# Resnorm graph network: a shorter last group of gathered edge rows, and three layers left out of the repeated fetches

**Profile.** One profiled execution on the slowest core, in us unless ns is written; L12 is line 12 of the kernel. 1 busy time (PEld: TensorE's weight loads), 2 busy tenths in 40 slices (PEclk: granted clock), 3 DMA queues, 4 the chain that ended last, 5 costly groups with the idle time before them and its releaser, 6 DMA issues.

```text
span 3819.0 us, 15632 instructions
## 1 busy us (share of the span) xinstructions
PE 358.7 (9%) x2106; PEld 322.4 (8%) x2106; DVE 2200.8 (58%) x3971; ACT 109.0 (3%) x209; POOL 2876.0 (75%) x2687
## 2 busy tenths in 40 slices
PE   1100000000100000000000000000000000444445
PEld 1000000000000000000000000000000000444445
DVE  9888889979701043356556984007531250576778
ACT  0000000000000000000000000010100000000111
POOL 7777777776767777777777887777777777777771
PEclk9999999999999999999999999999999998676676
DMA  1222121129122156334332111022111102455453
GB/s 29 31 38 28 26 33 22 22 47 39 23 33 46 26 130 122 61 100 116 100 112 89 28 32 34 11 34 68 34 38 44 41 26 64 106 137 137 119 132 103
DMA packets 446100, 235.01 MB, mean 62 GB/s; under 512 B 332104, under 2 KB 403967, under 8 KB 444840
## 3 DMA queue, kind: packets, MB, share of 16 engines
q1 hardware_dynamic: 268094, 95.48, 12.6%
q0 software_dynamic: 87328, 74.02, 11.3%
q10 hardware_dynamic: 90570, 64.49, 7.2%
HBM read 126.98 MB, written 110.93 MB: 62 GB/s over the span
## 4 chain that ended last, share of the span: by engine, by line
POOL 50%; issue 16%; DVE 3%; POOLq 1%; DMA 1%; PE 0%; SPq 0%; DVEq 0%
POOL arena L867 18%; POOL arena L857 10%; POOL arena L929 10%; POOL x_d L880 9%; POOL arena L875 3%; DVE arena L2009 1%; DVE arena L2006 1%; POOLq L867 0%; DMA tab_d<-arena 0%; PE ps_all L1132 0%; POOLq L857 0%; POOLq L929 0%; DMA rec_d<-arena 0%; POOLq L880 0%; DMA arena<-tab_d,arena 0%
## 5 line engine op out<-in xcount | busy, mean ns | idle before, releaser
L798 POOL DMA_INDIRECT arena<-in_x_dram,arena x784 | 819.6, 1045 | 261.9 <-issue 255.7
L867 POOL DMA_INDIRECT arena<-tab_d,arena x639 | 691.1, 1081 | 194.9 <-issue 194.9
L857 POOL DMA_INDIRECT arena<-rec_d,e_idx x429 | 471.5, 1099 | 151.6 <-issue 134.4
L1761 DVE TENSOR_TENSOR ps_all<-arena 128x640 f32<-128x640 f32 (+6 forms) x110 | 126.1, 1147 | 757.4 <-DMA arena<-tab_d,arena 376.5
L929 POOL DMA_INDIRECT arena<-x_d,arena x392 | 443.1, 1130 | 124.4 <-issue 124.4
L880 POOL DMA_INDIRECT x_d<-arena x323 | 329.3, 1020 | 98.5 <-issue 98.5
L1132 PE MATMUL ps_all<-arena 128*128 128x128 f32 x1176 | 235.0, 388 | 159.9 <-DVEq L2013 159.9
L1110 PE MATMUL ps_all<-ident,arena 128*128 128x128 f32 x98 | 24.0, 418 | 2320.6 <-DVEq L1979 2320.6
L1132 PEld LDWEIGHTS ps_all<-arena 128*128 128x128 f32 x1176 | 225.2, 297 | 171.2 <-issue 156.8
L1110 PEld LDWEIGHTS ps_all<-ident,arena 128*128 128x128 f32 x98 | 18.3, 216 | 2324.5 <-issue 2170.5
L875 POOL DMA_INDIRECT arena<-hist_d,arena x108 | 118.1, 1094 | 32.9 <-issue 32.9
(11 more groups left out here) (252 smaller groups left out, 1481.5 us busy)
## 6 DMA issues: line engine op xcount, KB each, us to landing
x_d<-arena ACTq DMA_DIRECT2D x48, 520.0 KB, 2.8
arena<-x_d SPq DMA_DIRECT2D x48, 520.0 KB, 4.0
arena<-in_x_dram,arena POOLq DMA_INDIRECT x784
rec_d<-arena ACTq DMA_DIRECT2D x14, 896.0 KB, 10.3
arena<-in_x_dram ACTq DMA_DIRECT2D x48, 256.0 KB, 2.9
out_dram<-arena ACTq DMA_DIRECT2D x48, 256.0 KB, 2.8
arena<-tab_d,arena POOLq DMA_INDIRECT x639, 2.4
tab_d<-arena SPq DMA_DIRECT2D x9, 1120.0 KB, 4.7
```

The lines of the kernel that those rows point to most:

```text
L798: nc.gpsimd.indirect_dma_start(hidden[h][:, c, a * C:(a + 1) * C], None, x, bass.IndirectOffsetOnAxis(ap=gx[:, a, g * GC + c:g * GC + c + ...
L857: nc.gpsimd.indirect_dma_start(rec[:, c, :], None, rec_d, bass.IndirectOffsetOnAxis(ap=e_idx[:, c:c + 1], axis=0), bounds_check=ROWS - 1, ...
L867: nc.gpsimd.indirect_dma_start(rec[:, c, 0:C], None, tab_d[it], read_index(c), bounds_check=P * HC - 1, oob_is_err=False).then_inc(s_round ...
L1761: done.inc(V.tensor_tensor(rise(n, at), ends_of(col, n, at), base, ALU.subtract))
```

**Timings so far.**

- median of three runs: 3813.15 us (3811.17 to 3815.01)
- the profiled execution's own time: 3820.78 us
- its span, first to last instruction: 3819.0 us
- POOL busy: 2876.0 us (75%), 2687 instructions
- DVE busy: 2200.8 us (58%), 3971 instructions
- PE / PE weight loads / ACT busy: 358.7 / 322.4 / 109.0 us
- DMA: 446100 packets, 235.01 MB

**Computes.**

```python
def step(f, _):                       # L0, 10 iterations
    up = jnp.maximum(f[edge_dst] - f[edge_src], 0.0) * sqrt_w
    inf_norm = jax.ops.segment_max(up, edge_src, num_segments=n)
    return (f + jnp.maximum(inf_norm, 0.0), None)
...
x = layernorm(x + L0(x, edge_weight, src, dst))
msg = (x * out_deg ** -0.5)[src] + edge_attr
agg = segment_sum(msg, dst)
x = layernorm(x + (agg @ weight) * in_deg ** -0.5 + bias)
```

**Change tried.** The 14 groups of gathered edge rows become 15: thirteen of 28 columns, one of 20, one of 8. The 784 gathers and their order stay. Of AR2 only the first four layers are fetched in the rounds (6 + 6 + 3 + 1 = 16 columns for 19), and of AU2 the first four in the histories; the other three keep what their record brought. DVE counts edges of nodes with over four destinations that are sources into another column of `faults`, so that such inputs take the general path. DVE's iterations and ACT's fills stay as they are.

```diff
+MOST = 4
...
+    HIDDEN = [GC] * (NC_ // GC - 1) + [20, 8]
+    NG = len(HIDDEN)
+    HIDDEN_OF = [sum(HIDDEN[:g]) for g in range(NG + 1)]
+    STORES = [len(range(h, NG, 2)) for h in range(2)]
...
+        def fetched_layers(b):
+            return gathered_layers(b)[:MOST]
+        ROUND_COLS = {AR1: CAPS[AR1][0], AR2: sum(CAPS[AR2][:MOST])}
...
-                for c in range(GC):
+                for c in range(HIDDEN[g]):
+                    at = HIDDEN_OF[g] + c
...
-                for k, n in ((AR2, COLS_OF[AR2]), (AR1, CAPS[AR1][0])):
+                for k, n in ((AR2, ROUND_COLS[AR2]), (AR1, ROUND_COLS[AR1])):
...
-                for col, n, at in gathered_layers(b):
+                for col, n, at in fetched_layers(b):
...
-                act.wait_ge(s_hland[h], (g // 2 + 1) * 2 * GC * 16)
-                act.dma_start(rec_d...[:, g * GC:(g + 1) * GC, 0:2 * C], hidden[h]).then_inc(s_hstored[h], 16)
+                act.wait_ge(s_hland[h], sum(HIDDEN[q] for q in range(h, g + 1, 2)) * 2 * 16)
+                act.dma_start(rec_d...[:, HIDDEN_OF[g]:HIDDEN_OF[g + 1], 0:2 * C],
+                              hidden[h][:, 0:HIDDEN[g]]).then_inc(s_hstored[h], 16)
...
             step(V.tensor_scalar(cls, cls, 2.0, None, ALU.add))
+            step(V.tensor_scalar(tmp[1], tmp[0], MOST + 0.5, None, ALU.is_gt))
+            step(V.tensor_tensor(tmp[1], tmp[1], real, ALU.mult))
+            step(V.tensor_reduce(faults[:, 6:7], tmp[1], AX.X, ALU.add))
...
-                v.wait_ge(s_hstored[h], NG // 2 * 16)
+                v.wait_ge(s_hstored[h], STORES[h] * 16)
...
-                v.wait_ge(s_round[AR2], it * COLS_OF[AR2] * 16)
+                v.wait_ge(s_round[AR2], it * ROUND_COLS[AR2] * 16)
```

More of the change, by code:

```diff
@@ L109, in resnorm_gnn @@
     NC_ = 392
-    NG = NC_ // GC
+    HIDDEN = [GC] * (NC_ // GC - 1) + [20, 8]
+    NG = len(HIDDEN)
+    HIDDEN_OF = [sum(HIDDEN[:g]) for g in range(NG + 1)]
+    STORES = [len(range(h, NG, 2)) for h in range(2)]
     assert P * NC_ == ROWS and ROWS <= SORTED and ROWS - E > 0 and T * P <= 65024 and C == 32
@@ L799, in _ @@
                             hidden[h][:, c, a * C:(a + 1) * C], None, x,
-                            bass.IndirectOffsetOnAxis(ap=gx[:, a, g * GC + c:g * GC + c + 1], axis=0)
+                            bass.IndirectOffsetOnAxis(ap=gx[:, a, at:at + 1], axis=0)
                         ).then_inc(s_hland[h], 16)
@@ L850, in _ @@
             for h in range(2):
-                pool.wait_ge(s_hstored[h], NG // 2 * 16)
+                pool.wait_ge(s_hstored[h], STORES[h] * 16)
             pool.wait_ge(s_degp, 16)
@@ L945, in _ @@
                 h = g % 2
-                act.wait_ge(s_hland[h], (g // 2 + 1) * 2 * GC * 16)
-                act.dma_start(rec_d.rearrange("(p c) f -> p c f", p=P)[:, g * GC:(g + 1) * GC, 0:2 * C],
-                              hidden[h]).then_inc(s_hstored[h], 16)
+                act.wait_ge(s_hland[h], sum(HIDDEN[q] for q in range(h, g + 1, 2)) * 2 * 16)
+                act.dma_start(rec_d.rearrange("(p c) f -> p c f", p=P)[:, HIDDEN_OF[g]:HIDDEN_OF[g + 1], 0:2 * C],
+                              hidden[h][:, 0:HIDDEN[g]]).then_inc(s_hstored[h], 16)
                 if g == NG // 2:
@@ L1939, in _ @@
                 layers, gathered = block_layers(b), len(gathered_layers(b))
-                landed = sum(sum(n for _, n, _ in gathered_layers(q)) for q in range(h, b + 1, 2))
+                landed = sum(sum(n for _, n, _ in fetched_layers(q)) for q in range(h, b + 1, 2))
                 v.wait_ge(s_hgot[h], landed * 16)
```

**Estimate beforehand.** POOL was taken to bound the second stage, and the last group's store the hand-over before it. Savings of 5.7 + 35.1 + 3.9 = 44.7 us from the 3813.15 us median gave 3768.5 us, range 3762 to 3778.

**Effect.** Change in run time: -1.1%.

The changed kernel takes 3771.14 us (median of 4 runs, 3768.86 to 3772.68), the kernel before beside it 3814.08 (4 runs). The ratio is 0.9885 with a 95% interval from 0.9874 to 0.9897: 42.9 us faster. In a later set of runs, again side by side, it was 3772.02 against 3813.83, ratio 0.9889 (0.9872 to 0.9905). The forecast was 3768.5 us within 3762 to 3778, and 44.7 us off the kernel before. The kernel before itself took about 3814 us in two sets of runs and 3822 us in two others, so times are compared within a set only.

What follows compares the result with a forecast made beforehand.

Steps and rivals of the forecast that it cites:

- The bound: From 1100.15 us to the last scatter at 3171.08 us POOL decides; each DMA removed shortens the span by its pitch.
- Part 1, the store: End of the first stage: storing 8 columns for 28 takes 3.8 us instead of 9.46, 5.7 us less.
- Part 2, the rounds: Nine rounds each lose 3 of 71 POOL DMAs, 27 at the undisturbed 1.30 us: 35.1 us less.
- mean-pitch rival: Removed DMAs save their mean pitch: rounds 37.4 us, histories 4.2, 47.3 us in all, 3765.9 us; chance 0.13.
- Its cover: Round ends: DVE keeps 3.2 us idle at least, plus 10 us of POOL fillers, so all 3.9 us per round come off.
- Part 3, the histories: Histories in POOL's list: 3 of 108 DMAs go at 1.30 us each, 3.9 us less.
- Part 4, the count: DVE's three added instructions, 1.9 us, hide in its 52.96 us idle time; POOL's pause near 941.33 costed at nothing.
- The sum: Whole kernel: 5.7 + 35.1 + 3.9 = 44.7 us less, giving 3768.5 us, 1.17% faster.
- The general path: A node with five destinations that are sources sends the whole program into the slow branch, over 30000 us; chance 0.03.
- The fixed store: End of the first stage: the last store's time isn't from its pieces; 39.0 us off in all, 3774.2 us; chance 0.10.
- DVE as the bound: In five rounds with background up to 3.9 us each stays; 25.2 us come off, 3788 us; chance 0.04.

Runs made afterwards that it cites:

- the split alone: Kernel before with only the last 28-column group split into 20 and 8, no layer left out, no count: 3818.02 us against 3822.92, ratio 0.9985.
- the kernel with 64 DMAs: Changed kernel fetching only AR2's first two layers in the rounds, 12 columns for 16, so its results are off: 3726.90 us.
- layers alone: Changed kernel with 14 equal groups, layers still left out and counted: 3781.07 us against 3822.92 for the kernel before, ratio 0.9894.

**Why the prediction was right, step by step.**

- **The bound.** POOL's list decides the second stage: right. 30 DMAs went and no new wait came, neither on POOL nor for DVE.
- **Part 1, the store: 5.7 us.** The store's own time came out as forecast: 9.46 to 3.92 us, 5.54 us less, with 3.8 us forecast. POOL's first record moved by 4.84 us in the pair of profiles and 5.2 with the split alone; the last gather's end varies by half a microsecond and more from run to run. The prediction has no term for the pause behind that record, which grew from 0.94 to 1.88 us, so 3.9 us are left at the second record (4.3 with the split alone).
- **Part 2, the rounds: 35.1 us.** Over seven and two profiles the rounds fell by 37.4 us, 2.3 us more than forecast. "I take 1.30: the excess over it comes with DVE's instructions, and all of those stay" held in rounds 5 to 9 (3.9 to 4.0 us each) and, for the greater part, in the excess itself over lists of 64 to 74 DMAs; it did not hold in rounds 2 to 4, which lost 4.6 to 5.1 us. That the sum equals the mean-pitch rival's 37.4 us is no proof of that rival: rounds 6 and 7 and the kernel with 64 DMAs speak against it. Where the surplus comes from stays open.
- **Its cover.** "3.2 us are left, and the 10 us of fillers behind them": 4.92 us were left, but the sentence overrated the fillers. They hide a late DVE once, not in each round; here it made no difference.
- **Part 3, the histories: 3.9 us.** 3.86 us less from the first history to the last scatter.
- **Part 4, the count.** Nothing, and no longer pause behind the tails' store (9.35 us for 9.90).
- **The sum.** 44.7 us against 42.9 and 41.8 us, with intervals that reach from 36 to 49. By the stages of the profiles, with part 1 taken at the second record, 3.9 + 37.4 + 3.9 = 45.2 us. The two agree within the intervals; the 2 to 3 us between them are not resolved, and the first and third stages differ by up to 3 to 3.5 us from profile to profile of kernels that do the same there. That the sum comes so near is in part luck: part 1 gave 1.8 us less than forecast and part 2 gave 2.3 us more.
- **The rivals.** The general path wasn't taken: the times are 3771 us, not tens of thousands. The fixed store is out by the last stores of 14, 8 and 2 columns, and DVE as the bound by its idle time ahead of AR1, never under 4.92 us in the profile of the changed kernel.

**What to carry to other kernels.**

Where one engine works through a list without waiting, a removed entry is worth something near the pitch of the quiet ones (1.24 to 1.40 us by step here, 1.33 over all steps, for a quiet pitch of 1.30). Whether the excess of the longer entries goes with it has to be measured; here most of it stayed. Look at what ends last at a hand-over between stages: there a smaller last piece shortened the wait by nearly the piece's own time, and moving a branch ahead of the wait gave as much again. Fillers behind a dependency hide a late engine once; over many rounds the longer of the two chains per round decides, with the waits for loads and stores that stand in it, so work out how far the other is from it before taking out more.

**What was not expected of the hardware.**

Passing the flag cost some 4 us on DVE in every kernel that began it after the store had landed: 2.80 us of "issue" alone in the changed kernel.

The pause behind POOL's first record follows the size of the last group, though the records and their order are the same: 0.94 us with 28 columns (kernel before, layers alone), 1.59 with 14, 1.88 with 8, 2.15 with 2. The records next to them wait 0.30 us. Nothing in the profile says what the pause waits for, and no run here tries it.
